# The output projection of a slot is issued behind the next slot's layer norm and transposes

## The edit

`front` is split into `front_ln` (load of the slot after, layer norm) and `front_tr` (transposes and their copies). Both for the next slot are now called inside `mid`, ahead of the matmuls of the output projection, and behind the update of the carried state (two DVE instructions, one ACT), which itself is emitted ahead of those matmuls now. So on PE the order was output projection, transposes, next q, and is now transposes, output projection, next q. On DVE and ACT the order of the instructions stays as it was. The last slot has no next one.

```diff
--- before.py
+++ after.py
@@ -458,7 +458,7 @@
                     out=dh[:, co:co + 512], in_=tp[:], func=AF.Copy),
                   reads=[tp], writes=[(dh_res, f"h{half}")])
 
-        def front(si):
+        def front_ln(si):
             if si >= NS:
                 return
             s, ch = slots[si]
@@ -487,6 +487,10 @@
             E("dve", lambda e, xt=xt: e.tensor_scalar(T["xnf"][:], xt[:], T["rstd"][:], T["mrstd"][:],
                                                       op0=ALU.mult, op1=ALU.subtract),
               reads=[xt, T["rstd"], T["mrstd"]], writes=[T["xnf"]])
+
+        def front_tr(si):
+            if si >= NS:
+                return
             tr_batch(T["xnf"], T["xnf"], T["xnt_h"], T["xnt_h"], 0)
 
         def mid(si):
@@ -718,6 +722,18 @@
             E("dve", lambda e: e.tensor_copy(T["yt_h"][:, 512:1024], T["pw"][:]),
               reads=[T["pw"]], writes=[(T["yt_h"], "h1")])
 
+            for hf, bank in [(0, "t0"), (1, "t1")]:
+                E("dve", lambda e, hf=hf, bank=bank, ncf=ncf: e.scalar_tensor_tensor(
+                    ncf[:, hf * 512:(hf + 1) * 512], ncf[:, hf * 512:(hf + 1) * 512],
+                    T["epend"][:], T[bank][0:8, 0:512], op0=ALU.mult, op1=ALU.add),
+                  reads=[(ncf, f"h{hf}"), T["epend"], T[bank]], writes=[(ncf, f"h{hf}")])
+            E("act", lambda e, nch_=nch_, ncf=ncf: e.activation(out=nch_[:], in_=ncf[:],
+                                                                func=AF.Copy),
+              reads=[(ncf, "h0"), (ncf, "h1")], writes=[nch_])
+
+            front_ln(si + 1)
+            front_tr(si + 1)
+
             for hf, bank in [(0, SBANKS[0]), (1, SBANKS[1])]:
                 for part in range(2):
                     def smm(e, hf=hf, bank=bank, part=part):
@@ -732,15 +748,6 @@
                     E("pe", smm,
                       reads=[(T["yt_h"], f"h{part}"), T["wo_h"]],
                       writes=[T[bank]])
-
-            for hf, bank in [(0, "t0"), (1, "t1")]:
-                E("dve", lambda e, hf=hf, bank=bank, ncf=ncf: e.scalar_tensor_tensor(
-                    ncf[:, hf * 512:(hf + 1) * 512], ncf[:, hf * 512:(hf + 1) * 512],
-                    T["epend"][:], T[bank][0:8, 0:512], op0=ALU.mult, op1=ALU.add),
-                  reads=[(ncf, f"h{hf}"), T["epend"], T[bank]], writes=[(ncf, f"h{hf}")])
-            E("act", lambda e, nch_=nch_, ncf=ncf: e.activation(out=nch_[:], in_=ncf[:],
-                                                                func=AF.Copy),
-              reads=[(ncf, "h0"), (ncf, "h1")], writes=[nch_])
 
 
         def back(si):
@@ -761,11 +768,11 @@
               reads=[xt])
 
         load_slot(0)
-        front(0)
+        front_ln(0)
+        front_tr(0)
         emit_prep()
         for si in range(NS):
             mid(si)
-            front(si + 1)
             back(si)
 
         pg.finalize(es, end_waits=pg.barrier_token())
```

## What the kernel has to compute

```python
xn = _layernorm(x, axis=-1)
q = (xn @ W_q.T); k = (xn @ W_k.T); v = xn @ W_v.T
b = (q * k).sum(-1) * SCALE                    # per head
a = -softplus(xn @ W_alpha_w.T + W_alpha_b).sum(-1)
...  # scan over time: ln = lse(a + ln, b); state = exp(a)*state + exp(b)*v
s = y @ W_o.T                                  # y: state / exp(ln), summed over heads
result = xn @ base_w.T + base_b
gating = softmax(xn @ router_w.T)
g = silu(result + lora_out * SCALING)
x = x + s * g
```

## Where the time went without the edit

| | before |
|---|---|
| time, median of 3 runs | 1325.05 us (1324.82 to 1326.61) |
| the profiled execution | 1325.87 us, span 1324.3 us on the slowest core |
| PE, PEld busy | 919.0 us (69%), 378.4 us (29%) |
| DVE, ACT, POOL busy | 519.5 us (39%), 449.6 us (34%), 109.4 us (8%) |
| output projection (L728), PE busy | 116.4 us into pal, 75.6 us into pw |
| transposes (L452), PE busy | 34.8 us |
| chain that ended last | PE 32%, DVE 24%, issue 16%, ACT 15%, DMA 12% |
| mean granted TensorE clock | 0.811 |

### Profiler output for the unedited kernel

The page is one execution under the profiler, slowest core; times in us unless marked ns, Lnnn a source line. Parts: engine busy times, 40 slices in busy tenths (PEclk is TensorE's granted clock), DMA queues, the critical chain, the costliest instruction groups (busy, mean ns, idle before and its releaser), DMA issues.

```text
span 1324.3 us, 13693 instructions; the slowest of 8 cores (1316.3 to 1324.3 us)
## 1 busy us (share of the span) xinstructions
PE 919.0 (69%) x4000; PEld 378.4 (29%) x4000; DVE 519.5 (39%) x1191; ACT 449.6 (34%) x838; POOL 109.4 (8%) x124
## 2 busy tenths in 40 slices
PE   1100077788877877877788777877777778777875
PEld 0000033333333333333333333333333333333332
DVE  0000234444444444444344444444444444444443
ACT  2233123333333323333333333333333333333332
POOL 3000000000000000000000000000000000000000
PEclk9755578887788878787888888788878898788878
DMA  3444100000000000000000000000000000000000
GB/s 111 143 149 153 56 17 33 33 33 32 17 33 33 32 17 32 33 33 32 32 33 33 16 33 33 33 17 33 32 33 32 33 33 32 25 24 33 33 2 32
DMA packets 17806, 53.90 MB, mean 41 GB/s; under 512 B 3044, under 2 KB 3300, under 8 KB 17734
## 3 DMA queue, kind: packets, MB, share of 16 engines
q1 hardware_dynamic: 9792, 33.82, 7.2%
q10 hardware_dynamic: 7942, 19.21, 4.6%
HBM read 36.12 MB, written 16.91 MB: 40 GB/s over the span
## 4 chain that ended last, share of the span: by engine, by line
PE 32%; DVE 24%; issue 16%; ACT 15%; DMA 12%; DVEq 1%; ACTq 0%; POOLq 0%; POOL 0%; SPq 0%
PE pv L607 12%; DVE wstf L672 5%; PE pal L728 3%; ACT L749 3%; ACT bsc L749 2%; PE pq L657 2%; ACT xnt_h L457 2%; PE pw L728 2%; DVE ncsf L737 2%; PE pk L657 2%; ACT xnf L469 2%; DVE bsc L663 2%; DVE xnf L521 2%; DVE bsc L751 2%; DVE xnf L519 2%
## 5 line engine op out<-in xcount | busy, mean ns | idle before, releaser
L607 PE MATMUL pv<-wb_h,xnt_h 128*128 128x512 bf16 x512 | 170.9, 494 | 34.3 <-DVE g_h L599 34.3
L757 POOL TENSOR_TENSOR xb<-bsc,xb 128x1024 f32<-128x1024 f32 x32 | 76.3, 2386 | 752.9 <-DVE bsc L754 752.9
L728 PE MATMUL pal<-wo_h,yt_h 128*128 128x512 bf16 x256 | 116.4, 608 | 18.2 <-ACT yt_h L715 13.4
L418 PE MATMUL pv<-wv_h,xnt_h 128*128 128x512 bf16 x512 | 116.1, 380 | 0.0
L663 DVE TENSOR_TENSOR bsc<-pq,m0r 128x512 f32<-128x512 f32 x32 | 22.1, 692 | 211.1 <-PE pq L657 211.1
L607 PEld LDWEIGHTS pv<-wb_h,xnt_h 128*128 128x128 bf16 x512 | 59.3, 120 | 131.2 <-issue 105.5
L418 PE MATMUL t<-rm_h,xnt_h 128*128 128x16 bf16 x256 | 11.2, 170 | 115.5 <-DMA rb<-yt_h 115.5
L503 PE MATMUL pq<-wq_h,xnt_h 128*128 128x512 bf16 x256 | 67.2, 385 | 33.7 <-ACT wq_h L334 16.4
L709 PE MATMUL pal<-wst_h,vh_h 128*128 128x128 bf16 x128 | 18.7, 301 | 96.6 <-ACT wst_h L677 96.6
L533 ACT ACT_TABLE_LOAD x31 | 39.8, 1283 | 128.5 <-DVE nmx L530 128.5
L728 PE MATMUL pw<-wo_h,yt_h 128*128 128x512 bf16 x256 | 75.6, 422 | 4.8
(11 more groups left out here) (142 smaller groups left out, 1356.4 us busy)
## 6 DMA issues: line engine op xcount, KB each, us to landing
xb<-x SPq DMA_DIRECT2D x32, 512.0 KB, 3.3
out<-xb SPq DMA_DIRECT2D x32, 512.0 KB, 2.7
bsc<-wv ACTq DMA_DIRECT2D x4, 512.0 KB, 3.5
xb<-wv ACTq DMA_DIRECT2D x4, 512.0 KB
bsc<-wb ACTq DMA_DIRECT2D x4, 512.0 KB, 3.3
xb<-wb ACTq DMA_DIRECT2D x4, 512.0 KB
bsc<-wo ACTq DMA_DIRECT2D x4, 512.0 KB, 3.2
xb<-wo ACTq DMA_DIRECT2D x4, 512.0 KB
```

The costliest lines, as they stand in the source:

```text
L418: last = e.matmul(dest_ap, xnth(k), wh[:, co:co + nblk], start=(k == 0), stop=(k == KCH - 1 and extra is None))
L607: e.matmul(dst, xnth(k), T["wb_h"][:, co:co + 512], start=(k == 0), stop=False)
L728: last = e.matmul(dst, T["yt_h"][:, k * 128:(k + 1) * 128], T["wo_h"][:, co:co + 512], start=(k == 0), stop=(k == KCH - 1))
L757: E("pool", lambda e, xt=xt: e.tensor_tensor(xt[:], T["bsc"][:], xt[:], op=ALU.add), reads=[T["bsc"], xt], writes=[xt])
```

## Forecast, written ahead of the run

Bound by latency, a chain from the y cast through the next slot's layer norm, transposes and projections; about 4.8 us lost in 31 of 32 slots: 149, 1325 + 149 = 1474; predicted 1470 us, between 1425 and 1510.

## Timing with the edit

Slower: a run takes 11.3% more time than it did.

| | before | after |
|---|---|---|
| time, median of 8 runs each | 1326.73 us | 1476.8 us (1475.86 to 1478.57) |
| ratio | | 1.1133 (95% interval 1.1118 to 1.1147) |
| slowest core of the profiled execution, span | 1324.3 us | 1475.1 us |
| PE, DVE, ACT busy | 919.0, 519.5, 449.6 us | 896.8, 524.2, 454.0 us |

What follows compares the result with a forecast made beforehand.

Steps and rivals of the forecast that it cites:

- The projection filled a free wait: PE before the transposes: the 16 projection matmuls filled the wait for the layer norm and cost nothing.
- PE can't fill the wait from behind: PE before the transposes: the moved matmuls can't move up into the wait, so PE idles about 6.8 us.
- Transposes to q, +5.4 us a slot: Next slot's q on PE: starts near 748.8 instead of 743.36, +5.4 us, with some 4.8 us at half clock.
- The matmuls at full clock: Between transposes and q: the 16 projection matmuls take about 3.6 us at full clock, q starting 3.2 us later.
- The half clock and the gaps: After PE's idle: at 1.2 GHz transposes take 1 us more, projections 1.4 more, and some is lost in gaps.
- Slack of 0.4 us behind v: End of v's matmuls (717.6) to v's cast (718.05): a slack of 0.4 us, so about 4.8 us a slot lost.
- Nothing is removed elsewhere: Rest of the slot: nothing is removed to offset the loss of about 4.8 us a slot.
- The way to a time that is not slower: DVE's silu wait hides the moved matmuls whole at full clock: about 1325 us; chances 0.01 faster, 0.02 within 0.2%.
- Its upper case: Transposes to q on PE: clock low for all of the moved work, about 1530 us.

## Review

### Why the prediction was right

The prediction gave 1470 us (1425 to 1510) and slower; measured were 1476.8 us. The main cause of the measured outcome is that the 16 matmuls of the output projection were taken out of a wait in which PE had nothing else to do and put between the transposes and the next slot's q, where nothing hides them: in the slot looked at, the chain of work that ended last runs through PE alone from the transposes (813.24 us) to the end of v (829.94). It is a loss of 5.4 us a slot there, 3.5 for the matmuls themselves and 1.9 for TensorE's lower clock behind the longer idle. With the transposes alone put back behind the projection, and everything else left as changed, the kernel is at 0.9985 (0.9968 to 1.0001) of the time before.

- **The projection filled a free wait.** This step of the prediction held. The transposes start 6.89 us after the last matmul of the recurrence (the y matmuls) before and 6.85 after, since the layer norm ends no earlier, so issuing the transposes ahead of the projection started nothing earlier. PE's total wait for the normalised rows grew from 23.1 to 223.8 us.
- **PE can't fill the wait from behind.** The moved matmuls had all their inputs at 807.23 us, when the second half of the cast of y ends (806.54 + 0.69), 6 us before the transposes start at 813.24, and none of them ran in that time. The Trainium skill says the same, in "PSUM — Partial Sum Buffer", section "Engine vs sequencer instructions": TensorE's matmuls start and complete in program order, while a weight load can overlap matmuls in flight. The trace agrees: the first weight load of the projection stands at 814.76 us, while the transposes run (813.24 to 815.18), and its first matmul at 814.98.
- **Transposes to q, +5.4 us a slot.** The time from the start of the transposes to q went from 1.46 to 6.83 us, +5.37. That this is so near is luck in part, as two errors of about 0.3 us cancelled. The matmuls at full clock were put at 3.2 us and cost 3.51: the 16 take 4.07 us and not the 3.6 of v's 16, since each of the two banks' sums has a step of 0.31 us between its halves, and the first starts 0.16 us before the 1.06 us of the transposes are over. The half clock and the gaps were put at 2.2, with some 4.8 us at 1.2 GHz; in the slot looked at it was 4.0, and the half clock cost 1.86. The prediction's own terms, 3.2 and 1.0 and 1.4 and gaps, come to 5.6 and more, and not to the 5.4 it wrote. The split comes from the kernel that does the projection both ahead of and behind the transposes: PE stays busy in the wait, the granted clock is 1.00 from the transposes to q, this stretch takes 4.97 us, and the kernel is at 1.0682 (1.0652 to 1.0712) of the time before, 60 us faster than the changed kernel although it has 16 matmuls a slot more.
- **Slack of 0.4 us behind v.** The prediction read it between the end of v's matmuls and v's cast on VectorE, and it held, at 0.41 us net. It has two parts. From q to the transpose of av, the per-head sums of the gate, the kernel gained 0.87 us a slot: before, PE waited 21.9 us in 31 slots for av, and after, that wait is gone, since v's last matmul ends later than av. From there to the matmuls with the base weight it lost 0.46 again: v's cast now starts only behind v's last matmul (at 830.05 us, 0.27 behind the transpose of av, where before it started 0.23 ahead of it), VectorE copies av's transpose behind that cast, and PE's wait for the exponential next in line grew from 25.4 to 40.5 us.
- **Nothing is removed elsewhere.** The rest of the slot changed by -0.13 us. Sum: 5.37 - 0.41 - 0.13 = 4.82 (rounded terms), and 31 x 4.82 = 149 us. The prediction wrote 4.8, but its own 5.4 less 0.4 is 5.0, which gives 1325 + 31 x 5.0 = 1480 us. Measured without the rest of the slot it is 4.96; that 4.8 was hit is a slip that the -0.13 made good.
- **The way to a time that is not slower**, in which VectorE's wait for silu hides the moved matmuls, didn't come about. Before, VectorE's first multiply of silu with the projection waited for silu in all 32 slots; after, in 16 of them, and in the other 16 for pal's matmuls, by the releaser that the trace shows. In the slot looked at VectorE has av ready at 828.64 + 0.68 = 829.32 us, and PE begins the transpose of it at 829.78, right behind v. So PE's line was the longer one, by less than half a microsecond; a kernel with q ahead of the projection, which would have shown how much VectorE's line costs by itself, wasn't tried.

The forecast stood at 1470 where its sum said 1474; the measured time is 3 us above the sum. Its upper case, the clock low for all of the moved work, was put at about 1530; by the same durations (3.2 + 3.5 - 0.4 us a slot, or 1 us more with the transposes) it is 1520 to 1551.

### What to carry to other kernels

Where an engine works through its instructions in program order, work that is ready belongs ahead of the instruction that waits, and not behind it: look which instructions of the engine fill the idle time before a group (here 23 us of waiting for the layer norm in the whole kernel) before moving the group forward. An instruction moved forward gains nothing where its own input comes no earlier. And on PE an emptied wait was paid twice here, once with the work that has to be done later and once with the clock at which it is done: of 5.37 us a slot 1.86 were the clock. Before the change the projection ran partly at 1.2 GHz too (mean granted clock 0.70 and 0.50 in two of them), but inside the wait, where it cost next to nothing (6.89 us from the y matmuls to the transposes, against 6.85 without it there).

### What the runs showed of the hardware

- Work added to an idle stretch of PE can make a kernel faster: 16 redundant matmuls a slot took the changed kernel from 1.113 to 1.068 of the time before. With them the granted clock was 1.00 from the transposes to q; without them it was 0.50 in the idle of 6.8 us and on average 0.70 in the 6.6 us behind it.
- The clock can fall after PE has begun to work again. With 8 of the 16 matmuls left ahead of the transposes PE idled 2.7 us in one slot; the granted clock was 1.00 through the idle, and 0.63 on average in the 4.6 us behind it. In 19 of the 31 slots it fell after the transposes had begun. Moving 8 matmuls thus cost 3.06 us a slot and moving all 16 cost 4.82.
- A second group of four matmuls into a bank starts late even when nothing is to be waited for: four matmuls of 128x512 are started in 0.86 us at full clock, and four with the step from one group to the next among them in 1.17.
- With the projection left out altogether (the kernel then lacks the product with W_o), the kernel was still slower than before, at 1.0157 (1.0133 to 1.0182): in the slot looked at the transposes (1.94 us against 1.06) and q's 8 matmuls (3.47 us against 2.20) ran at 1.2 GHz.
